# A macaron block on one core: one ring of three PSUM banks, a new order, and the token sum added by VectorE

### What is the reference?

```python
def fp4_linear(x, w):                 # blocks of 16 along the last dimension
    return einsum('bsk,nk->bsn', fp4_quant_dequant(x), fp4_quant_dequant(w))
def ffn(x):                           # 256 -> 704 -> 256
    return fp4_linear(silu(fp4_linear(x, w_gate)) * fp4_linear(x, w_up), w_down)
def attn(x):
    q, k = x @ Wq.T + bq, x @ Wk.T + bk
    a = softmax(q @ k.T / sqrt(256))
    a = eye(512) + a
    a = a - mean(a, axis=-1)          # the mean is 2/512: a sum over all tokens
    return a @ x
x = x + 0.5 * ffn(layernorm(x))
x = x + attn(layernorm(x))
x = x + 0.5 * ffn(layernorm(x))
```

### What does the change do?

The bank `tr_a` joins the outputs: `out_ps` is now a ring of three banks, in which down, both halves of attention, both projections and the token sum take turns in one order. A bank is free once the reader of the result three turns before is done, and each kind of result has a semaphore of its own for that. VectorE adds the token sum to all four tiles of x1 in one instruction that reads PSUM, broadcast over the tiles; ScalarE's copy, GpSimd's addition and the buffer `token_sum` are gone. The order of the instructions in a slot and the ages are new on every engine, as are the places of the first slots among the weights' preparation. The loop body starts one iteration later and ends one earlier, so it runs 13 times in place of 14. Down's last product takes all 128 rows in place of the 64 that hold data.

```diff
-LOOP_FROM, LOOP_TO = 3, SEQS - 1
+LOOP_FROM, LOOP_TO = 4, SEQS - 2
...
-A_TURNS = (("q1", "afront", 5), ("sum", "afront", 6), ("q0", "afront", 4))
-OUT_TURNS = (("down", "tile", 5), ("att0", "query", 6), ("att1", "query", 7))
+OUT_TURNS = (("down", "tile", 7), ("q0", "afront", 8), ("q1", "afront", 8), ("sum", "afront", 9), ("att0", "query", 9), ("att1", "query", 9))
+OUT_BANKS = 3
...
-        tr_a = pb("tr_a", [P, 512])
         sc_ps = pb("sc_ps", [P, 2, 512])
-        out_ps = pb("out_ps", [P, 2, 512])
+        out_ps = pb("out_ps", [P, OUT_BANKS, 512])
...
+        def read(turn, pair):
+            name, item = info["turns"][turn]
+            done = reader_done[name]
+            return done.sem, done.at(item + 1, pair)
...
-                if s.afront[7] is not None:
-                    b = s.afront[7]
-                    pool.wait_ge(a_free.sem, a_free.at(turn_sum[b] + 1, pair))
-                    pool.wait_ge(x1_own_done.sem, x1_own_done.at(TILES * (b + 1), pair))
-                    g.tensor_tensor(x1[:, b % 2, :, :], x1[:, b % 2, :, :],
-                                    token_sum[:, :].unsqueeze(1).broadcast_to([P, TILES, D]), ALU.add).then_inc(x1_ready.sem, 1)
...
-                    a_.activation(token_sum[:, :], tr_a[:, 0:D], ACT.Copy, scale=1.0 / (SP * SX)).then_inc(a_free.sem, 1)
...
+                if s.afront[9] is not None:
+                    b = s.afront[9]
+                    dve.wait_ge(out_full.sem, out_full.at(turn_sum[b] + 1, pair))
+                    dve.wait_ge(x1_own_done.sem, x1_own_done.at(TILES * (b + 1), pair))
+                    v.scalar_tensor_tensor(out=x1[:, b % 2, :, :], in0=out_bank(turn_sum[b]).unsqueeze(1).broadcast_to([P,
+                            TILES, D]), scalar=1.0 / (SP * SX), in1=x1[:, b % 2, :, :], op0=ALU.mult, op1=ALU.add).then_inc(sum_added.sem, 1)
```

More of the change, by code:

```diff
@@ L115, in schedule @@
                 start(s, "afront")
+            if j == 0 and 1 <= it + 1 < SEQS:
+                start(s, "load")
+            if j == 0 and 0 <= it - 3 < SEQS:
+                start(s, "store")
             slots.append(s)
@@ L121, in schedule @@
             s.front[k], s.afront[k] = past.get("front"), past.get("afront")
[L122 to L131, removed]
+            s.load[k], s.store[k] = past.get("load"), past.get("store")
+    info["turns"] = []
+    for name, _, _ in OUT_TURNS:
+        info[name] = {}
+    for s in slots:
+        items = dict(tile=s.tile, query=s.query, front=s.front, afront=s.afront)
+        for name, what, age in OUT_TURNS:
+            if items[what][age] is not None:
+                info[name][items[what][age]] = len(info["turns"])
+                info["turns"].append((name, items[what][age]))
     return slots, info
@@ L435, in w_bank @@
             return ap if to is None or len(to.shape) == 2 else ap.rearrange("p (c o) -> p c o", o=P)
-        first_front = {s.j - TILES: s for s in slots if s.it < 0 and s.j >= TILES}
-        first_slot = [s for s in slots if (s.it, s.j) == (0, 0)][0]
-        rest = slots[slots.index(first_slot) + 1:]
+        early = [s for s in slots if (-1, TILES) <= (s.it, s.j) <= (0, 0)]
+        rest = slots[slots.index(early[-1]) + 1:]
         def blocks(ap, n):
@@ L507, in emit @@
             def emit(s, pair):
-                if s.j == 0 and 1 <= s.it + 1 < SEQS:
-                    b = s.it + 1
+                if s.store[9] is not None:
+                    b = s.store[9]
+                    last = [n for n, (ffn, seq, t) in enumerate(info['tile']) if (ffn, seq, t) == (2, b, TILES - 1)][0]
+                    at = b if pair is None else pair * 2 + b
+                    sp.wait_ge(down_added.sem, down_added.at(last + 1, pair))
+                    sp.dma_start(out_view[at] if pair is None else out_view[bass.ds(at, 1)].rearrange('s p t d -> (s p) t d'),
+                            x3[:, b % 2, :, :]).then_inc(stored[b % 2].sem, 16)
@@ L510, in emit @@
+                if s.load[4] is not None:
+                    b = s.load[4]
                     at = b if pair is None else pair * 2 + b
                     if b >= 2:
[L512 to L522, removed]
+                        last = [n for n, (ffn, seq, t) in enumerate(info['tile']) if (ffn, seq, t) == (1, b - 2, TILES - 1)][0]
+                        sp.wait_ge(down_added.sem, down_added.at(last + 1, pair))
@@ L528, in emit @@
                     sp.dma_start_transpose(hT[:, n % 2, :, :], h_dq[:, n % 2, :]).then_inc(hT_in[n % 2].sem, 16)
[L529 to L547, removed]
+                if s.query[9] is not None:
+                    turn_probs(s.query[9], 0, pair)
+                if s.afront[8] is not None:
+                    turn_tokens(s.afront[8], 0, pair)
+                    turn_tokens(s.afront[8], 1, pair)
+                if s.query[9] is not None:
+                    turn_probs(s.query[9], 1, pair)
             walk(sp, slots, emit)
@@ L590, in emit @@
[L590 to L601, removed]
@@ L664, in emit @@
             def emit(s, pair):
+                if s.tile[6] is not None:
+                    n = s.tile[6]
+                    act.wait_ge(xq_done.sem, xq_done.at(n + 1, pair))
+                    if pair is not None or n >= 2:
+                        act.wait_ge(q_done.sem, q_done.at(n - 1, pair))
+                    a_.activation(h_y[:, n % 2, :], h_xq[:, n % 2, :], ACT.Abs, scale=LIFT).then_inc(lifted.sem, 1)
+                if s.afront[8] is not None:
+                    b = s.afront[8]
+                    act.wait_ge(a_own_done.sem, a_own_done.at(2 * b + 2, pair))
+                    act.wait_ge(a_xs_done.sem, a_xs_done.at(TILES * b + 4, pair))
+                    for t in (2, 3):
+                        a_.activation(x1[:, b % 2, t, :], x1[:, b % 2, t, :], ACT.Identity, scale=a_own[:, t:t + 1],
+                                bias=a_own[:, TILES + t:TILES + t + 1]).then_inc(x1_own_done.sem, 1)
@@ new lines, in emit @@
+                if s.afront[6] is not None:
+                    b = s.afront[6]
+                    act.wait_ge(a_shift_done.sem, a_shift_done.at(b + 1, pair))
+                    if pair is not None or b >= 1:
+                        act.wait_ge(xs_lo_done.sem, xs_lo_done.at(b, pair))
+                    for t in (0, 1):
+                        a_.activation(a_xs[:, t, :], x1[:, b % 2, t, :], ACT.Identity, scale=a_rstd[:, t:t + 1],
+                                bias=a_shift[:, t:t + 1]).then_inc(a_xs_done.sem, 1)
@@ new lines, in emit @@
+                if s.afront[5] is not None:
+                    b = s.afront[5]
+                    act.wait_ge(a_nm_done.sem, a_nm_done.at(2 * b + 2, pair))
+                    if pair is not None or b >= 1:
+                        act.wait_ge(a_ve_done.sem, a_ve_done.at(b, pair))
+                    for t in (2, 3):
+                        a_.activation(a_scrap2[:, t, :], x1[:, b % 2, t, :], ACT.Square, bias=a_nm[:, t:t + 1],
+                                accum_out=a_ss[:, t:t + 1]).then_inc(a_ss_done.sem, 1)
@@ new lines, in emit @@
+                if s.front[2] is not None:
+                    f = s.front[2]
+                    ffn, seq = info['front'][f]
+                    src = x0 if ffn == 1 else x2
+                    if ffn == 1:
+                        act.wait_ge(x_loaded[seq % 2].sem, x_loaded[seq % 2].at(16 * (seq // 2 + 1), pair))
+                    else:
+                        act.wait_ge(att0_added.sem, att0_added.at(QPS * seq + 1, pair))
+                        act.wait_ge(att1_added.sem, att1_added.at(QPS * seq + 1, pair))
+                    if pair is not None or f >= 1:
+                        act.wait_ge(f_nm_done.sem, f_nm_done.at(2 * f - 1, pair))
+                    for t in (0, 1):
+                        a_.activation(f_scrap1[:, t, :], src[:, seq % 2, t, :], ACT.Copy, accum_out=f_sum[:,
+                                t:t + 1]).then_inc(f_sum_done.sem, 1)
@@ new lines, in emit @@
+                if s.afront[9] is not None:
+                    b = s.afront[9]
+                    act.wait_ge(rho_full.sem, rho_full.at(b + 1, pair))
+                    if pair is not None or b >= 1:
+                        act.wait_ge(bias_done.sem, bias_done.at(QPS * b, pair))
+                    a_.activation(rho[:, :], sc_ps[:, 0, 0:TILES], ACT.Identity, scale=rho_unit[:, :], bias=beta16[:,
+                            :]).then_inc(rho_done.sem, 1)
+                if s.afront[6] is not None:
+                    b = s.afront[6]
+                    for t in (2, 3):
+                        a_.activation(a_xs[:, t, :], x1[:, b % 2, t, :], ACT.Identity, scale=a_rstd[:, t:t + 1],
+                                bias=a_shift[:, t:t + 1]).then_inc(a_xs_done.sem, 1)
@@ new lines, in emit @@
+                if s.front[4] is not None:
+                    f = s.front[4]
+                    ffn, seq = info['front'][f]
+                    src = x0 if ffn == 1 else x2
+                    if ffn == 1:
```

(135 more changed lines are left out.)

821 lines of the change are left out of this document (341 added, 480 removed).

### What does the profiler show before the change?

One profiled execution on the slowest core, in us unless ns is written; L12 is line 12 of the kernel. 1 busy time (PEld: TensorE's weight loads), 2 busy tenths in 40 slices (PEclk: granted clock), 3 DMA queues, 4 the chain that ended last, 5 costly groups with the idle time before them and its releaser, 6 DMA issues.

```text
span 2372.8 us, 45698 instructions
## 1 busy us (share of the span) xinstructions
PE 2049.9 (86%) x12746; PEld 1184.7 (50%) x12746; DVE 2135.3 (90%) x3961; ACT 1752.3 (74%) x4475; POOL 831.4 (35%) x759
## 2 busy tenths in 40 slices
PE   2578998989899898989989899998999988899976
PEld 1244555555555455555555555555555545555543
DVE  5668999999899999989999999998989989999965
ACT  2477887877788787778778777877777877787752
POOL 3233333343233334324334333433433333343321
PEclk6799999999999999999999999999999999999987
DMA  1234444455454445445445444454545444454532
GB/s 55 52 74 80 97 88 99 94 98 102 91 97 87 100 92 99 96 90 99 91 90 100 93 96 96 86 104 83 105 89 98 95 87 98 88 103 97 90 68 61
DMA packets 741595, 214.23 MB, mean 90 GB/s; under 512 B 706464, under 2 KB 741152, under 8 KB 741408
## 3 DMA queue, kind: packets, MB, share of 16 engines
q1 hardware_dynamic: 741408, 212.54, 45.2%
HBM read 19.53 MB, written 16.78 MB: 15 GB/s over the span
## 4 chain that ended last, share of the span: by engine, by line
issue 60%; POOL 15%; DVE 10%; ACT 10%; PE 3%; DMA 1%; POOLq 1%; DVEq 0%; ACTq 0%; SPq 0%
POOL tile_area L612 6%; POOL x_later L618 3%; POOL f_rstd L589 2%; POOL a_rstd L564 1%; ACT a_xs L755 1%; DVE tile_area L1009 1%; ACT xs_hi L793 1%; ACT a_xs L774 1%; PE out_ps L1259 1%; PE gu_ps L1205 1%; DVE f_t L1018 1%; DVE tile_area L1111 1%; ACT L908 1%; ACT L762 1%; ACT f_xn L785 1%
## 5 line engine op out<-in xcount | busy, mean ns | idle before, releaser
L1205 PE MATMUL gu_ps<-wgu_hi,xT 128*128 128x512 f16 (+1 forms) x3072 | 929.4, 364 | 87.1 <-ACT tile_area L908 41.6
L612 POOL TENSOR_TENSOR tile_area<-tile_area,h_rs 128x704 f32<-128x704 f32 x256 | 381.9, 1492 | 1229.9 <-DVE h_rs L1060 1229.9
L1205 PE MATMUL gu_ps<-wgu_lo,xT 128*128 128x512 f16 (+1 forms) x1536 | 559.2, 364 | 0.0
L1205 PEld LDWEIGHTS gu_ps<-wgu_hi,xT 128*128 128x128 f16 x3072 | 302.5, 98 | 423.4 <-ACT tile_area L908 52.5
L1259 PE MATMUL out_ps<-wd_hi,hT 128*128 128x256 f16 x1536 | 370.2, 283 | 86.8 <-DMA hT<-h_dq 45.0
L1259 PE MATMUL out_ps<-wd_lo,hT 128*128 128x256 f16 (+1 forms) x1536 | 384.4, 284 | 0.0
L1111 DVE SCALAR_TENSOR_TENSOR tile_area<-gu_ps,gu_unit,tile_area 128x704 f32<-128x704 f32 x256 | 237.6, 928 | 53.9 <-PE gu_ps L1205 28.6
L717 ACT ACTIVATE h_y<-tile_area 128x704 bf16<-128x704 f32 x256 | 200.9, 785 | 79.5 <-POOL tile_area L612 78.1
L908 ACT ACTIVATE tile_area<-gu_ps,gu_unit 128x704 f32<-128x704 f32 x256 | 213.6, 834 | 50.8 <-PE gu_ps L1205 50.3
L1124 DVE TENSOR_REDUCE h_am<-tile_area 128x44 f32<-128x704 f32 x256 | 226.3, 884 | 6.7
L1009 DVE SCALAR_TENSOR_TENSOR tile_area<-h_y,tile_area 128x704 f32<-128x704 bf16 x256 | 226.7, 885 | 2.8 <-ACT h_y L717 2.5
(11 more groups left out here) (170 smaller groups left out, 4007.2 us busy)
## 6 DMA issues: line engine op xcount, KB each, us to landing
x<-in_L_attn_x SPq DMA_DIRECT2D x32, 512.0 KB, 4.0
out<-x_later SPq DMA_DIRECT2D x32, 512.0 KB, 3.6
hT<-h_dq SPq DMA_TRANSPOSE x256, 3.6
pT<-p SPq DMA_TRANSPOSE x128, 3.1
xT<-f_dq SPq DMA_TRANSPOSE x64, 4.3
w_raw<-in_L_ffn_w_down SPq DMA_DIRECT2D x1, 704.0 KB, 7.5
w_raw<-in_L_ffn_w_gate SPq DMA_DIRECT2D x1, 640.0 KB, 4.6
w_raw<-in_L_ffn_w_up SPq DMA_DIRECT2D x1, 640.0 KB, 5.7
```

Source lines behind the costliest of these rows:

```text
L612: g.tensor_tensor(blocks(h_xq[:, n % 2, :], FB), blocks(hid[:, n % 2, :], FB), per_block(h_rs[:, n % 2, 0:FB], FB), ALU.mult).then_inc(xq_ ...
L1205: ins = t_.matmul(dst, x, y, start=(i == 0), stop=(i == len(todo) - 1))
```

### How long did it take before?

| | before |
|---|---|
| median of 3 runs | 2368.0 us (2363.9 to 2368.68) |
| span of the profiled execution | 2372.8 us |
| TensorE (PE) busy | 2049.9 us, 86% |
| VectorE (DVE) busy | 2135.3 us, 90% |
| ScalarE (ACT) busy | 1752.3 us, 74% |
| GpSimd (POOL) busy | 831.4 us, 35% |

### Faster or slower?

Change in run time: -4.2%.

The changed kernel takes 2266.85 us (median, 2263.64 to 2269.35) against 2365.95 us of the kernel before in the same runs: a ratio of 0.9584, 95% interval 0.9557 to 0.961, so 99 us less. The span of the profiled execution fell from 2372.8 to 2264.2 us, by 108.6 us.

The account below looks back on a forecast made before the run. The prediction took VectorE to set the pace in the steady middle. From 2368 us it added 40 for the token sum and took off 66 of waits, giving 2342 us, range 2295 to 2408.

Parts of the forecast that it names:

- VectorE sets the pace: In the steady middle VectorE, busy 281.21 and 279.01 of 300 us, was taken as the limit, ahead of TensorE and ScalarE.
- The token sum costs +40 us: 32 additions of 1024 elements move onto VectorE, estimated at 1.25 us each with an operand in PSUM: +40 us.
- The new order pays 66 us of the 98 us in waits: In the middle, about two thirds of VectorE's 98 us of waits for scores, gate-up products and the like go: -66 us.
- the 39 us, which were to stay: VectorE's waits put down to issue at the loop body's first instruction, 39.3 us, were to stay, as the loop stays.
- I expect the pair to exchange times at no gain.: VectorE's two products writing h_dq, 833 and 530 ns, swap places around the reciprocal and were to swap times, gaining nothing.

### Why was the prediction right in its direction and wrong in its size?

The prediction was 2342 us (2295 to 2408) from three terms: +40 us for the token sum on VectorE, -66 us of VectorE's idle time, and nothing from the two products that write h_dq (the low one from h_sl, the high one from h_sh). It measured 2266.85 us. In VectorE's own terms, +40 us of busy time and -66 us of idle time were forecast; busy time fell by 54 us (2135.3 to 2081.6) and idle time by 55 us (237.5 to 182.6).

- **VectorE sets the pace.** Right for the changed kernel: when two reorderings on VectorE alone were undone in it, VectorE's instructions were held up 101 us longer, its waits grew by 3 us, and the kernel took 2386.51 us, about 116 us more by the ratios. (An instruction is called held up here by what it took beyond its group's median, where that was over 0.25 us; each time a GpSimd instruction was running.) Only half right for the kernel before: with the two products exchanged in it, VectorE was held up 92 us less and the kernel took 28 us less, as VectorE waited 55 us more, mostly for ScalarE.
- **The token sum costs +40 us.** Right as a duration: 32 instructions of 1211 ns, 38.8 us. Not as a net cost everywhere: in the kernel before, the sum moved to VectorE alone cost 7 us (ratio 1.0034, 1.0022 to 1.0047), as waits and small gaps shrank by 33 us.
- **The new order pays 66 us of the 98 us in waits.** Right in kind, and near in size partly by luck. The 98 us are idle time scaled up from two stretches, and not all waits: from 200 us after the start to 110 us before the end VectorE was idle 118 us, of which 39 us stood at the loop's start, 33 us were gaps below 0.25 us, and 46 us were longer waits for other engines. Those 46 us fell to 20, the gaps from 33 to 12, and the 39 us, which were to stay, to 32.
- **"I expect the pair to exchange times at no gain."** This step failed. It took the low product's mean of 833 ns as the price of standing behind the reciprocal. Its median was 461 ns; 61 of 256 were held up by 92 us in all, because a GpSimd instruction had begun just ahead of them: 32 stood behind an addition to x2, during which GpSimd's product began, and 29 met xs_lo (the low part of the attention norm) already running. In the changed kernel the product behind the reciprocal starts ahead of GpSimd's product in 251 of 256 tiles (0.16 us in the median) and is not held up (524 ns at the longest); xs_lo now meets f_sl, a shorter hold-up, 29 times for 16 us in place of 53. The pair fell from 349.0 to 256.1 us. With the two products exchanged in the kernel before, held-up time fell from 94 to 2 us. In the changed kernel VectorE's held-up time fell by 57 us (94 to 37), as other instructions are now held up a little.
- **Not in the sum at all:** how closely VectorE's instructions follow each other. They overlap more where one does not read what the one ahead writes; `h_am` no longer stands directly behind `hid`, which it reads (20 us). Gaps below 0.25 us and overlaps together gave 52 us.

The main cause of the measured gain is the two halves of the new order together. VectorE's instructions are placed so that GpSimd holds them up less and they start closer on each other, and the order of the other engines with the ring of three banks feeds VectorE well enough that this shortens the kernel. The span fell by 57 us of hold-ups, 52 us of small gaps and overlaps, 34 us of waits and 5 us of other durations, less the 39 us of the token sum: 109 us. With the token sum on VectorE each half alone gave nothing: VectorE's new places in the old order of the others took 2384.65 us (ratio 1.0075; its waits rose from 188 to 265 us, 117 us of it for a SiLU that ScalarE got to late), the old places in the new order took 2386.51 us (also 1.0075), both together 0.9584. The third bank is needed in this order: with two banks it took 2456.27 us, and TensorE waited 268 us for VectorE to read one.

TensorE's granted clock does not explain the gain. As a mean share of the higher level, 2.4 GHz, it was 0.97 and 0.95 in the two stretches of the middle before, and 0.99 in both after; with VectorE's two reorderings undone it was 0.99 and 1.00, and the gain was gone.

How much of the feeding is due to ScalarE's order, to TensorE's, or to sharing the three banks in place of keeping one apart was not separated; nor were the loop's 13 iterations in place of 14 and down's 128 rows tried by themselves.

### What carries over to other kernels?

Look at the median and the longest duration of an instruction, not only its mean: a fast VectorE instruction with some very long ones may be held up by a GpSimd instruction that began just before, and that shows as busy time. Place it directly behind what releases GpSimd, so that it starts first; that does not help against a GpSimd instruction which another engine releases, as in 29 of the 61 cases here. When the busiest engine gets cheaper and the time does not fall, see which in-order neighbour it now waits for; here the order had to be changed on both sides.

### What did the runs show of the hardware that was not expected?

- A held-up VectorE instruction ends a little less than its own duration after the GpSimd instruction that held it up, as if it had done next to nothing until then: the low h_dq product, 0.46 us by itself, 0.38 us after (median of 61 in the kernel before); h_t, 0.88 us, 0.75 us after, and f_s, 0.19 us, 0.05 us after (changed kernel with VectorE's reorderings undone). So the time lost goes by the GpSimd instruction and not by VectorE's: f_s took up to 2117 ns.
- It can be GpSimd that loses, even where its record starts first: in the changed kernel a_rstd took 1.89 us (1.01 us in the kernel before) when h_q, of 0.88 us, began 0.11 us after it.
- `h_am`, directly behind the instruction that it reads from, started 34 ns after its end (median of 194 in the kernel before); most instructions start 0.08 us before the end of the one ahead.
